# A Swin block over 128 window rows: eight blocks instead of four in the body of the loop, and the mask chosen when the program is written

### What is the reference?

```python
def _window_attention(x, w_qkv, pos_emb, w_out, b_out):
    x = jnp.roll(x, (-disp, -disp), axis=(1, 2))
    q, k, v = (part(t) for t in jnp.split(x @ w_qkv, 3, axis=-1))   # windows of 49 tokens
    dots = jnp.einsum('bhwid,bhwjd->bhwij', q, k) * HEAD_DIM ** (-0.5)
    dots = dots + pos_emb[rel[..., 0], rel[..., 1]]
    dots = dots.at[:, :, -nw:].add(ul)         # the last row of windows of an image
    dots = dots.at[:, :, nw - 1::nw].add(lr)   # the last window of each row
    out = jnp.einsum('bhwij,bhwjd->bhwid', jax.nn.softmax(dots, axis=-1), v)
    ...
    return jnp.roll(out @ w_out + b_out, (disp, disp), axis=(1, 2))

x = x + _window_attention(_ln(x, ln1_g, ln1_b), w_qkv, pos_emb, w_out, b_out)
h = _ln(x, ln2_g, ln2_b)
return x + jax.nn.gelu(h @ w_mlp1 + b_mlp1) @ w_mlp2 + b_mlp2
```

### What was edited?

The body of the loop holds eight steps instead of four, so the loop goes round 14 times instead of 29, with 112 blocks inside instead of 116 and four more steps written out behind it. The rings still hold four buffers, so the counting of rounds of a ring gets its own constant. With eight steps in the body each place always has the same row of windows, and VectorE's offset into the bias becomes a constant. The instructions of a step on each engine, their order and their sizes stay.

```diff
 AHEAD, BEHIND = 3, 3
-UNROLL = 4
+RING = 4
+UNROLL = 8
 FIRST_STEP, LAST_STEP = -AHEAD, BLOCKS - 1 + BEHIND
 FULL_FIRST = BEHIND + 3
 FULL_STEPS = (BLOCKS - AHEAD - FULL_FIRST) // UNROLL * UNROLL
@@
     def rounds(self):

-        r = self.base // UNROLL
-        return r if self.i is None else self.i + r
+        r = self.base // RING
+        return r if self.i is None else self.i * (UNROLL // RING) + r
@@
                 flat = bias_sb[:, :, :, :, :].rearrange("p a b w j -> p (a b w j)")
-                if b.base % UNROLL != UNROLL - 1:
-                    at = last_pair
-                else:
-                    at = b.rounds() % 2 * (2 * ROWS) + last_pair
-                return flat[:, bass.ds(at, ROWS)]
+                at = last_pair + (2 * ROWS if b.base % NW == NW - 1 else 0)
+                return flat[:, at:at + ROWS]
```

### Where does the old version spend its time?

One profiled execution on the slowest core, in us unless ns is written; L12 is line 12 of the kernel. 1 busy time (PEld: TensorE's weight loads), 2 busy tenths in 40 slices (PEclk: granted clock), 3 DMA queues, 4 the chain that ended last, 5 costly groups with the idle time before them and its releaser, 6 DMA issues.

```text
span 2952.2 us, 154534 instructions
## 1 busy us (share of the span) xinstructions
PE 2807.4 (95%) x64394; PEld 2532.3 (86%) x64394; DVE 2192.7 (74%) x6028; ACT 1940.9 (66%) x4357; POOL 2103.3 (71%) x2059
## 2 busy tenths in 40 slices
PE   7999999999999999999999999999999999999997
PEld 5988888888888888888888898888988889888896
DVE  4887777777777777787777777777777778777785
ACT  3766666666667666676666676666666667666775
POOL 4777667777677666777777776766776677777774
PEclk9999999999999999999999999999999999999999
DMA  1000000000000000000000000000000000000000
GB/s 29 16 18 18 15 16 16 18 16 16 16 18 17 16 15 18 18 16 17 17 16 16 18 17 16 15 16 18 17 15 16 18 16 17 16 17 17 15 17 11
DMA packets 31662, 49.24 MB, mean 17 GB/s; under 512 B 5554, under 2 KB 30980, under 8 KB 31076
## 3 DMA queue, kind: packets, MB, share of 16 engines
q1 hardware_dynamic: 30740, 39.34, 4.5%
q10 hardware_dynamic: 336, 0.44, 0.1%
HBM read 20.51 MB, written 19.27 MB: 13 GB/s over the span
## 4 chain that ended last, share of the span: by engine, by line
PE 94%; issue 4%; DVE 1%; SPq 0%; ACT 0%; POOL 0%; DMA 0%; DVEq 0%; ACTq 0%
PE qk_ps L816 18%; PE pT_ps L927 13%; PE s_ps L913 13%; PE o_ps L945 11%; PE v_ps L816 10%; PE o_ps L958 10%; PE up_ps L894 10%; PE up_ps L816 8%; PE v_ps L866 1%; PE qk_ps L826 1%; SPq L249 0%; DMA x_in<-in_x 0%; SPq L261 0%; DVE gT L733 0%; POOL rstd L368 0%
## 5 line engine op out<-in xcount | busy, mean ns | idle before, releaser
L387 POOL TENSOR_TENSOR s_sb<-s_sb,s_max 113x588 f32<-113x588 f32 x512 | 601.4, 1175 | 358.6 <-DVE s_max L656 348.8
L394 POOL TENSOR_TENSOR probs<-s_sb,s_rec 113x588 f32<-113x588 f32 x512 | 602.5, 1177 | 153.8 <-DVE s_rec L669 140.7
L927 PE MATMUL pT_ps<-ident,probs 113*113 113x113 f32 x3072 | 519.3, 279 | 0.5 <-ACT pT L483 0.3
L483 ACT ACTIVATE pT<-pT_ps 113x294 f32<-113x294 f32 x1024 | 422.1, 412 | 137.1 <-PE pT_ps L927 134.8
L648 DVE TENSOR_TENSOR s_sb<-s_ps,bias_sb 113x588 f32<-113x588 f32 x512 | 392.2, 766 | 159.9 <-PE s_ps L913 158.0
L927 PEld LDWEIGHTS pT_ps<-ident,probs 113*113 113x113 f32 x3072 | 423.6, 181 | 31.1 <-ACT pT L483 0.6
L816 PE MATMUL qk_ps<-hT_lo,wqkv_hi 97*128 97x400 f32 x768 | 348.9, 454 | 99.2 <-issue 88.0
L913 PEld LDWEIGHTS s_ps<-k_sb,q_sb 32*49 32x49 f32 x24576 | 343.4, 123 | 106.9 <-issue 83.2
L457 ACT ACTIVATE q_sb<-qk_ps 128x400 f32<-128x400 f32 x384 | 194.8, 507 | 360.6 <-PE qk_ps L816 349.9
L913 PE MATMUL s_ps<-k_sb,q_sb 32*49 32x49 f32 x24576 | 411.2, 210 | 7.0 <-issue 6.8
L662 DVE TENSOR_REDUCE s_sum<-s_sb 113x12 f32<-113x588 f32 x512 | 388.1, 758 | 20.8 <-ACT s_sb L474 20.7
(11 more groups left out here) (74 smaller groups left out, 5615.4 us busy)
## 6 DMA issues: line engine op xcount, KB each, us to landing
x_in<-in_x SPq DMA_DIRECT2D x128, 147.0 KB
out<-x SPq DMA_DIRECT2D x128, 147.0 KB
wqkv_raw<-in_w_qkv ACTq DMA_DIRECT2D x1, 432.0 KB, 5.9
w_raw<-in_w_mlp SPq DMA_DIRECT2D x2, 144.0 KB
bias_sb<-in_mask SPq DMA_DIRECT2D x1, 173.0 KB
wout_sb<-in_w_out SPq DMA_DIRECT2D x1, 144.0 KB
pos_sb<-in_pos_emb SPq DMA_DIRECT2D x7, 1.3 KB
ident<-in_identity SPq DMA_DIRECT2D x1, 64.0 KB, 2.6
```

The costliest lines, as they stand in the source:

```text
L387: eng.tensor_tensor(at, at, s_max[:, p].unsqueeze(2).broadcast_to([SPAN, HEADS, TOK]), ALU.subtract).then_inc(shifted, 1)
L394: eng.tensor_tensor(probs[:, p].rearrange("q h w j -> q (h w) j")[:, :, 0:TOK], s_sb[:, p].rearrange("q b c (w j) -> q (b c w) j", w=2), s ...
L483: eng.activation(pT[:, p % 2, CH * half:CH * half + CH].rearrange("q c h i -> q (c h) i"), pT_ps[0:SPAN, 0:CH * 128].rearrange("q (c i) -> ...
L927: last = eng.transpose(pT_ps[0:SPAN, 128 * j:128 * j + SPAN], probs[:, p, CH * half + j].rearrange("q w j -> q (w j)")[:, 0:SPAN], ident[0 ...
```

### How long did it take before?

| | |
|---|---|
| time, median of 3 runs | 2954.39 us (2952.11 to 2956.7) |
| profiled execution: time, span | 2954.04 us, 2952.2 us |
| TensorE matmuls busy (weight loads: 86%) | 2807.4 us (95%) |
| VectorE / GpSimd / ScalarE busy | 74% / 71% / 66% |
| chain that ended last | PE 94%, issue 4%, DVE 1% |
| mean granted TensorE clock | 0.964 of full speed |
| DMA over the span | 17 GB/s; queue of instructions 9.31 MB |

### Did it help?

Run time went down by 3.9%.

The changed kernel takes 2837.97 us (median of 4 runs, 2835.44 to 2841.62) where the kernel before takes 2954.43 us on the same chip: a ratio of 0.9607, with a 95% interval of 0.959 to 0.9623. That is faster by 116 us; the spans of the two profiled executions, 2952.2 and 2839.8 us, differ by 112 us. The forecast was 2857 us with a range of 2840 to 2882, so the direction was right and the gain was larger than the range allowed.

A forecast was written before the change was run, and what follows sets the result against it. TensorE was taken to bound the kernel, with a costly first step after each jump back. Fifteen fewer jumps at 6.5 us, about 97 us, taken from 2954 gave 2857 us, between 2840 and 2882.

The forecast's parts named there:

- TensorE bounds the loop and the other engines have room: Loop body: TensorE's steps run back to back at 20.9 to 21.6 us; VectorE, GpSimd, ScalarE work 15 to 17.
- VectorE's constant offset: VectorE in the loop: off the path, since VectorE has 4 us to spare in each step.
- After the jump TensorE stands for its own instructions: First step of each round: TensorE stands about 3.1 us with only its own instructions to wait for.
- The same instructions are fetched either way: Instruction supply: the longer body changes nothing in what is fetched; no size given.
- Behind the jump the clock is at 0.50: First step of a round: granted clock 0.50 (1.2 GHz) after the stand; step takes 28.50 us, others average 21.12.
- the cost of one jump, put at 6.5 us: Loop rounds: average 91.0 us less four plain steps of 21.1 leaves 6.5 us; fifteen jumps fewer, about 97 us.
- other price of 7.4 us: Cost of one jump in the round shown; with it the time would be 2843 us.
- The rival that was named: Longer body: 98 plain steps slow to 22.3 us, costing 118 us against 97 saved; 2975 us; slower given 0.02.

### Why the forecast had the right cause and too small a gain

**The main cause.** What the change takes away is TensorE's own jump back to the head of the loop, 13 in place of 28, and each costs 7.5 us of its round: 112 of the 116 us gained. In the kernel before that is 3.1 us of standing, 3.2 us of slower matmuls behind it and 1.2 us in the third and fourth steps. With the body of eight steps on TensorE alone, the other engines and the mask left as they were, the kernel took 2834 us on chip 12, where the changed kernel took 2833 and the kernel before 2940. With eight steps on every engine but TensorE it took 2949 us there. With no jump at all it took 2740 us there, 93 us less than with 13, about 7 us each. TensorE's arithmetic for the counts goes as well in that form; plain steps of 20.86 us in place of 20.91 put its part at some 6 us.

**TensorE bounds the loop and the other engines have room: right.** TensorE's matmuls are busy through a plain step of 20.9 us, and VectorE, the fullest of the others, for 17 us of it. Shortening the others' loops gained nothing, so VectorE's constant offset was rightly put at zero.

**After the jump TensorE stands for its own instructions: right.** It stood for 88 us at 28 jumps before and 39 us at 13 after, 3.1 and 3.0 us each. The branch record of a jump that TensorE takes lasts 3.6 to 3.7 us in the median, that of the one that leaves the loop 83 ns, and that of a branch on another engine 40 to 67 ns. A 16 KB packet of instructions starts 0.1 to 0.8 us after TensorE stops there in the stretches looked at, and TensorE starts 1.5 to 1.7 us after it has landed, at all 25 jumps of the kernel before between 200 and 2480 us. With fewer jumps there are fewer such packets (568, 538 and 511 of them with 28, 13 and 0 jumps); beyond what TensorE's program fills in one pass, at 256 instructions a packet, that is 1.7 a jump before and 1.4 after. The Trainium skill, "Runtime: NRT & Kernel Launch", section "Instruction fetch mechanics", says that instructions are fetched ahead in sequence in 16 KiB blocks, and that a taken branch to a target outside what is held must wait for a DMA fetch of it; the packets of 16 KB agree, as does the wait that is missing where the loop is left. The Trainium skill, "Advanced Engine Details and Errata", section "Control Flow Timing", has about 108 ns for a compare-and-branch; the 83 ns of the one that falls through is somewhat less, and on TensorE the 3.6 us of the taken one are what counts here.

**The same instructions are fetched either way: not so, but without a price.** TensorE's queue brought 30 packets of 16 KB fewer, and the queue that goes by the other engines' loops brought 183 packets of 8 KB in place of 18. With eight steps on TensorE alone that queue stayed at 18, and the kernel took 2834 us, where the changed kernel with 182 such packets took 2833 on the same chip.

**Behind the jump the clock is at 0.50: right.** The clock fell to the 1.2 GHz level at each of the 28 jumps before and the 13 left, and nowhere else in the loop, at the latest 1.6 us after TensorE had started again; at 0.50 it stayed for 7.2 us a jump on average before and 6.3 after. The mean granted clock rose from 0.964 to 0.983, which by the two spans is 116 us fewer at half speed. Beyond a plain step and its stand, the first step behind a jump took 3.15 us before and 2.94 after, 50 us less over all jumps. So the slow matmuls behind a jump cost about as much as the standing does (49 us less). A stand of 1.2 us made by a DMA, with no jump anywhere, let the clock fall in 8 of 14 cases, so a jump is not needed for it. The end of the kernels agrees: there TensorE stands 1.9 us for VectorE, with no jump near, and in six of seven profiles the clock fell within 3.3 us of the start of that stand. That the 3 us at a jump bring the fall by their length alone was not tested. The Trainium skill, "TensorE: Matmul & The Clock Gate", section "HAM oscillation — how this bites in real kernels", tells of stands of TensorE behind which the next work starts at the slow clock; the trace agrees, as the first 2 us behind the changed kernel's first jump ran at 0.50.

**The step that failed: the cost of one jump, put at 6.5 us, measured at 7.5.** The forecast took the mean round of 91.0 us and subtracted four "plain" steps of 21.1 us, which was the mean of steps two to four of one round. That mean held part of the round's own cost: the third step of the body averages 21.95 us before and 21.93 after, and the fourth 21.06 and 21.39, while the second, and steps five to eight of the new body, run at 20.9. The excess of 1.2 to 1.6 us comes once in a round of TensorE and is not repeated in the steps that the longer body adds. Against 20.9 us the jump costs 91.1 - 83.6 = 7.5 us, and 15 of them 112 us, which is the difference of the two spans; the forecast had 97. The right figure could be read before: of the three steps behind the first, the middle one alone was slow (20.89, 21.56 and 20.90 us), and the seven steps ahead of the loop's first jump took 20.8 to 20.9 us, but for one. The forecast's other price of 7.4 us, from one round, is near 7.5 by luck: the first step of that round took 28.5 us where the mean is 27.2, and its slow third step was counted into the plain ones. What a jump costs also differs between executions: on chip 12 it is 6.8 us in a profile of the changed kernel.

**What the excess is, as far as it is shown.** In the kernel before, in all 27 stands of TensorE over 0.35 us away from the jump (150 to 2480 us), the matmul starts 1.2 to 1.55 us after a 16 KB packet of instructions has landed, although only 11% of all moments lie 1.15 to 1.7 us behind one; in the changed kernel the same holds (up to 1.58 us) for 20 of 21. So these too are most likely waits for instructions. They follow TensorE's rounds when the other engines have rounds of another length, and they are gone in the form without a jump, which also lacks TensorE's arithmetic for the counts. Why they come at the third and fourth step of a body, and already in the first round, which no jump precedes, stays open.

**The rival that was named, plain steps that fall to 22.3 us in longer code, did not happen.** Steps five to eight of the body took 20.9 us, and 112 steps in a row 20.88 us on average. The step of 22.3 us was misread as straight code. It ends at 214.4 us, and TensorE had entered the loop at 149.2 us, as the register move of the loop's head in the kernel before shows:

```profile
L91 PEldq MOVE  x1: 29/29/29, 149.2 to 149.2; - x1
```

So it is the third step of the loop's first round, the same slow place as in the later ones; the three steps measured ahead of the loop took 20.85 to 20.86 us. Read so, it would have shown the part of the round's cost that the forecast missed.

### What carries over to other kernels?

Where an engine that bounds a loop runs thousands of instructions a round, look at its branch record and at the first wait of the round: a taken jump on TensorE cost 3 us of standing here and about as much again at the lower clock, and a longer body on that engine alone, with fewer jumps, saved it. Price such a cost by rounds, against the fastest step of the same work and not against the mean of the other steps, for a cost of the round can be spread over several of them. A cause with two parts (a stand, and the clock behind it) is priced from the whole step, as the idle time at the jump alone shows less than half of it (3.1 of 7.5 us here).

### What did the runs show of the hardware?

A branch that TensorE takes back to the head of a body of four or eight steps lasts 3.4 to 4.5 us in its record; one that falls through lasts 83 ns, and one on VectorE, ScalarE, GpSimd or SyncE 40 to 67 ns. Entering the loop from above cost TensorE nothing: the first step of the first round took 20.9 us. And a stand of only 1.2 us was enough, in 8 of 14 cases, for the granted clock to fall to 0.50 behind it.
